# Paired score tiles and split normalisation in attention, feed-forward weights on the GpSimd queue, layer norm issued earlier

### What does this kernel compute?

```python
def attn(x):                       # 32 query heads, 8 key/value heads, head dim 64
    q = (x @ Wq.T + bq) / 8        # k, v alike, 8 heads
    sim = q @ k.T + slope[g] * -abs(pos_i - pos_j)      # ALiBi, slope = 2**(-g/4)
    return (softmax(sim) @ v) @ Wo.T
def ffn(x):                        # hidden 8192
    hidden = silu(x @ W1.T) * (x @ W3.T)
    return fwht(hidden) @ W2.T     # Walsh-Hadamard transform over the hidden axis
x = x + layernorm(attn(layernorm(x)))
x = x + layernorm(ffn(layernorm(x)))
```

### What does the change do?

Attention handles two key tiles at once: two score matmuls fill a pair of banks, and one bias operation and one exponential work on 1024 columns (a last odd tile goes alone, so 3 operations each in place of 5 or 6). The normalisation of a head is split: weighted sum, reciprocal and broadcast stay two heads behind, the product and the final copy move to three heads behind. In p5 the loads of W1, W3 and W2 are issued by GpSimd in place of SyncE, and `ln2_stats(g + 1)` is issued ahead of `up(g)` in place of behind it.

```diff
-                    for idx, st in enumerate(sts):
-                        bk = k3 % 4
+                    while idx < len(sts):
+                        w = 2 if idx + 1 < len(sts) else 1
+                        bank0 = (kp % 2) * 2
...
+                        for q in range(w):
...
-                                    deps=[qtc_tok[c], qk_war.get(k3 - 4), t_kt_done, t_vo_done])
+                                        deps=[qtc_tok[c], qk_war.get(kp - 2), t_kt_done, t_vo_done]
+                                        if q == 0 else [],
+                                        inc=(q == w - 1))
...
-                                     E.scalar_tensor_tensor(ESTS[es][:, :], rb[:, u:u + 512],
-                                                            sp_, PA(b2), ALU.mult, ALU.add),
-                                     deps=[t_qk, stt_war.get(k3 - 4)])
+                                     E.scalar_tensor_tensor(
+                                         ESTS[es][:, 0:512 * w_],
+                                         bass.AP(rb, u, [[RW, 128], [-128, w_], [1, 512]]),
+                                         sp_, PSA[:, b0 * 512: b0 * 512 + 512 * w_],
+                                         ALU.mult, ALU.add),
+                                     deps=[t_qk, stt_war.get(kp - 3)])
...
                         if jg >= 2:
-                            p3_pvdiv(jg - 2)
+                            p3_pvd1(jg - 2)
+                        if jg >= 3:
+                            p3_pvd2(jg - 3)
...
-                    t_w1 = p.dma("sp", f"w1s{wsl}", W1B[wsl][:, :], w1tb[hb, :, :], deps=wfree)
-                    t_w3 = p.dma("sp", f"w3s{wsl}", W3B[wsl][:, :], w3tb[hb, :, :], deps=wfree)
+                    t_w1 = p.dma("pool", f"w1s{wsl}", W1B[wsl][:, :], w1tb[hb, :, :], deps=wfree)
+                    t_w3 = p.dma("pool", f"w3s{wsl}", W3B[wsl][:, :], w3tb[hb, :, :], deps=wfree)
...
-                    t_w2 = p.dma("sp", f"w2s{wsl}", W2PS[wsl][:, :],
+                    t_w2 = p.dma("pool", f"w2s{wsl}", W2PS[wsl][:, :],
...
             for g_ in range(N5):
+                if g_ + 1 < N5:
+                    ln2_stats(g_ + 1)
                 up(g_)
                 if g_ + 1 < N5:
-                    ln2_stats(g_ + 1)
                     ln2_apply_tr(g_ + 1, dwn_ev.get((g_ - 1, 1, 7)), up_last[g_])
```

More of the change, by code:

```diff
@@ L52 @@
 B3F_COLS = 7744 + 2048
-EST0, RCF0, BC0, TMP0 = 0, 2048, 2560, 3072
+EST0, RCF0, BC0, TMP0 = 0, 3072, 7744, 8768
 def stiles_for_chunk(c):
@@ L473, in build @@
                 RBF = BIG2[0:1, 26240:26752]
-                ESTS = [B3F[:, EST0 + i * 512: EST0 + (i + 1) * 512] for i in range(4)]
+                ESTS = [B3F[:, EST0 + i * 1024: EST0 + (i + 1) * 1024] for i in range(3)]
                 RCF = B3F[0:1, RCF0:RCF0 + 512]
@@ L492, in p3_qse @@
                 def p3_qse(c, j, jg):
-                    k3 = st3["k3"]
+                    kp = st3["k3"]
                     sts = stiles_for_chunk(c)
@@ L499, in p3_qse @@
                     t_exp_last = None
-                    for idx, st in enumerate(sts):
-                        bk = k3 % 4
[L502 to L508, removed]
-                                    deps=[qtc_tok[c], qk_war.get(k3 - 4), t_kt_done, t_vo_done])
-                        qtc_reader[c] = t_qk
-                        t_stt = p.op("dve", lambda E, b2=bk, u=u0, sp_=slope, es=esl:
-                                     E.scalar_tensor_tensor(ESTS[es][:, :], rb[:, u:u + 512],
-                                                            sp_, PA(b2), ALU.mult, ALU.add),
-                                     deps=[t_qk, stt_war.get(k3 - 4)])
-                        qk_war[k3] = t_stt
-                        t_exp = p.op("act", lambda E, ii=idx, es=esl, b3=pb:
-                                     E.activation(b3[:, ii * 512:(ii + 1) * 512], ESTS[es][:, :], AF.Exp),
@@ new lines, in p3_qse @@
+                    idx = 0
+                    while idx < len(sts):
+                        w = 2 if idx + 1 < len(sts) else 1
+                        bank0 = (kp % 2) * 2
+                        t_qk = None
+                        for q in range(w):
+                            st = sts[idx + q]
+                            t_qk = p.op("pe", lambda E, s=sg, hh=h, ss=st, b2=bank0 + q, jj=j, qb=c % 2:
+                                        E.matmul(PA(b2),
+                                                 KTv[s:s + 64, (hh // 2) * 2048 + ss * 128: (hh // 2) * 2048 + (ss + 1) * 128],
+                                                 qtc_ap(qb, tau(jj), s, s + 64),
+                                                 start=True, stop=True),
+                                        deps=[qtc_tok[c], qk_war.get(kp - 2), t_kt_done, t_vo_done]
+                                        if q == 0 else [],
+                                        inc=(q == w - 1))
+                        qtc_reader[c] = t_qk
+                        u0 = 1920 + c * 512 - sts[idx] * 128
+                        esl = kp % 3
+                        t_stt = p.op("dve", lambda E, b0=bank0, u=u0, sp_=slope, es=esl, w_=w:
+                                     E.scalar_tensor_tensor(
[4 more added lines that the diff above has]
+                                     deps=[t_qk, stt_war.get(kp - 3)])
+                        qk_war[kp] = t_stt
+                        t_exp = p.op("act", lambda E, ii=idx, es=esl, b3=pb, w_=w:
+                                     E.activation(b3[:, ii * 512: ii * 512 + 512 * w_],
+                                                  ESTS[es][:, 0:512 * w_], AF.Exp),
@@ L518, in p3_qse @@
                                      deps=[t_stt, pv_war.get(jg - NPB)])
-                        stt_war[k3] = t_exp
+                        stt_war[kp] = t_exp
                         t_exp_last = t_exp
-                        k3 += 1
-                    st3["k3"] = k3
+                        kp += 1
+                        idx += w
+                    st3["k3"] = kp
                     head_meta[jg] = (c, j, t_exp_last)
-                def p3_pvdiv(jg):
+                BCS2 = [B3F[0:64, BC0 + i * 512: BC0 + (i + 1) * 512] for i in range(2)]
@@ L526, in p3_pvdiv, with p3_pvd1 @@
+                def p3_pvd1(jg):
                     c, j, t_exp_last = head_meta[jg]
@@ L553, in p3_pvdiv, with p3_pvd2 @@
                     t_bce = p.op("act", lambda E, jj2=j2:
-                                 E.activation(BCS, PSB[0:64, 1024 + jj2 * 512: 1024 + jj2 * 512 + 512],
+                                 E.activation(BCS2[jj2], PSB[0:64, 1024 + jj2 * 512: 1024 + jj2 * 512 + 512],
                                               AF.Identity),
-                                 deps=[t_bc, mul_war.get(jg - 1)])
+                                 deps=[t_bc, mul_war.get(jg - 2)])
                     bce_war[jg] = t_bce
+                def p3_pvd2(jg):
+                    c, j, _ = head_meta[jg]
+                    j2 = jg % 2
                     t_mul = p.op("dve", lambda E, jj2=j2:
-                                 E.scalar_tensor_tensor(TMP, BCS, 1.0,
+                                 E.scalar_tensor_tensor(TMP, BCS2[jj2], 1.0,
                                                         PSB[0:64, jj2 * 512: jj2 * 512 + 512],
                                                         ALU.bypass, ALU.mult),
-                                 deps=[t_bce, bv_war.get(jg - 1)])
+                                 deps=[bce_war[jg], bv_war.get(jg - 1)])
                     mul_war[jg] = t_mul
@@ L587, in build @@
                         if jg >= 2:
-                            p3_pvdiv(jg - 2)
+                            p3_pvd1(jg - 2)
+                        if jg >= 3:
+                            p3_pvd2(jg - 3)
                         jg += 1
-                p3_pvdiv(jg - 2)
-                p3_pvdiv(jg - 1)
+                p3_pvd1(jg - 2)
+                p3_pvd2(jg - 3)
+                p3_pvd1(jg - 1)
+                p3_pvd2(jg - 2)
+                p3_pvd2(jg - 1)
                 t_attn_done = [bv_war[jg - 1], bv_war[jg - 2]]
```

### What does the profiler show before the change?

How to read it: one execution, slowest core, us unless ns; L and a number is a source line. 1 busy time by engine, 2 the same in 40 slices (tenths; PEclk the granted TensorE clock), 3 DMA queues, 4 the chain that set the end, 5 groups by cost and what they waited for, 6 DMA issues and landing times.

```text
span 12432.4 us, 99429 instructions; the slowest of 8 cores (12314.3 to 12432.4 us)
## 1 busy us (share of the span) xinstructions
PE 8607.0 (69%) x34560; PEld 3515.0 (28%) x34560; DVE 3668.7 (30%) x4739; ACT 2254.5 (18%) x3607; POOL 939.9 (8%) x1828
## 2 busy tenths in 40 slices
PE   3450029555554855555898787988879878798797
PEld 0110014111122411111343343443434334343343
DVE  4550032666644256664301111011110111101101
ACT  0000020444433034443200110001100011000100
POOL 0117714000000300000000000000000000000000
PEclk9999999555566965555899998998989999899888
DMA  8549944000023310002434434444343443444334
GB/s 177 134 124 96 99 82 60 16 7 7 0 73 123 47 28 7 7 0 48 149 152 134 154 137 147 155 134 152 140 151 151 135 155 138 147 156 132 145 118 133
DMA packets 563096, 1291.19 MB, mean 104 GB/s; under 512 B 132402, under 2 KB 304434, under 8 KB 472498
## 3 DMA queue, kind: packets, MB, share of 16 engines
q1 hardware_dynamic: 308146, 1108.55, 25.6%
q0 software_dynamic: 254464, 176.28, 12.6%
HBM read 1276.18 MB, written 218.10 MB: 120 GB/s over the span
## 4 chain that ended last, share of the span: by engine, by line
PE 45%; DVE 3%; DMA 3%; ACT 2%; issue 1%; DVEq 0%; POOL 0%; SPq 0%; ACTq 0%; POOLq 0%
PE PSA L754 15%; PE PSA L748 15%; PE PSA L789 7%; PE PSB L789 7%; DVE B3F L201 1%; DMA B3B<-w2pt 1%; PE PSA L620 1%; PE PSB L620 1%; DMA BIG<-w3tb 1%; DVE BIG L804 1%; DVE B3F L830 1%; DMA B3F<-xmid 1%; ACT B3F L207 1%; ACT B3F L204 1%; ACT B3F L824 1%
## 5 line engine op out<-in xcount | busy, mean ns | idle before, releaser
L748 PE MATMUL PSA<-BIG 128*128 128x512 bf16 x8192 | 3163.9, 386 | 417.6 <-DMA BIG<-w1tb 415.8
L754 PE MATMUL PSA<-BIG 128*128 128x512 bf16 x8192 | 3162.9, 386 | 13.8 <-DMA BIG<-w3tb 13.8
L763 DVE TENSOR_TENSOR BIG<-B3F,PSA 128x512 bf16<-128x512 f32 x512 | 351.7, 687 | 3372.6 <-ACT B3F L760 3372.6
L748 PEld LDWEIGHTS PSA<-BIG 128*128 128x128 bf16 x8192 | 812.7, 99 | 1421.8 <-issue 558.9
L789 PE MATMUL PSA<-B3B,BIG 128*128 128x512 bf16 x4096 | 1083.0, 388 | 74.5 <-DVE BIG L804 41.0
L754 PEld LDWEIGHTS PSA<-BIG 128*128 128x128 bf16 x8192 | 812.8, 99 | 1019.2 <-issue 155.7
L789 PE MATMUL PSB<-B3B,BIG 128*128 128x512 bf16 x4096 | 1075.9, 386 | 0.0
L543 DVE RECIPROCAL B3F<-PSB 1x512 f32<-1x512 f32 x256 | 858.1, 3352 | 237.9 <-PE PSB L535 237.9
L549 PE MATMUL PSB<-BIG,ones 1*64 1x512 bf16 x256 | 153.7, 600 | 1108.7 <-ACT BIG L545 1108.7
L760 ACT ACTIVATE B3F<-PSA 128x512 f32<-128x512 f32 x512 | 305.8, 597 | 3247.2 <-PE PSA L748 3184.8
L512 DVE SCALAR_TENSOR_TENSOR B3F<-rb,PSA 128x512 f32<-128x512 bf16 x1408 | 860.9, 673 | 53.3 <-PE PSA L505 51.7
(11 more groups left out here) (83 smaller groups left out, 5874.8 us busy)
## 6 DMA issues: line engine op xcount, KB each, us to landing
BIG<-w1tb SPq DMA_DIRECT2D x256, 1024.0 KB, 4.8
BIG<-w3tb SPq DMA_DIRECT2D x256, 1024.0 KB, 7.0
B3B<-w2pt SPq DMA_DIRECT2D x1024, 256.0 KB, 2.7
B3F<-xin SPq DMA_DIRECT2D x64, 1024.0 KB, 6.7
B3F<-xmid SPq DMA_DIRECT2D x64, 1024.0 KB, 6.9
BIG<-w2t POOLq DMA_DIRECT2D x64, 512.0 KB, 7.7
ubuf<-BIG SPq DMA_DIRECT2D x64, 512.0 KB, 3.7
BIG<-ubuf POOLq DMA_DIRECT2D x128, 256.0 KB, 4.3
```

Source lines behind the costliest of these rows:

```text
L748: E.matmul(PA(b2), W1B[s][:, d * 256 + h2 * 128: d * 256 + h2 * 128 + 128], XN2T[:, d * 512:(d + 1) * 512], start=(d == 0), stop=(d == NT ...
L754: E.matmul(PA(b2), W3B[s][:, d * 256 + h2 * 128: d * 256 + h2 * 128 + 128], XN2T[:, d * 512:(d + 1) * 512], start=(d == 0), stop=(d == NT ...
L763: E.tensor_mul(hidT[:, h2 * 512:(h2 + 1) * 512], SIL1, PA(b2)),
```

### What were the times without the change?

| what | value |
|---|---|
| profiled execution, its time | 12434.14 us |
| span of its slowest core | 12432.4 us |
| TensorE matmul busy | 8607.0 us, 69% |
| VectorE busy | 3668.7 us, 30% |
| ScalarE busy | 2254.5 us, 18% |
| mean granted TensorE clock, dies 0 and 1 | 0.837, 0.844 |
| L512 bias on VectorE, 1408 times | 860.9 us busy, 673 ns each |
| L543 reciprocal on VectorE, 256 times | 858.1 us busy, 3352 ns each |
| L760 Silu on ScalarE, 512 times | 305.8 us busy, 3247.2 us idle before it, most of it for L748 |
| L748 first matmul of `up`, idle before it | 417.6 us, of that 415.8 us for the load of w1tb |

### What happened to the run time?

Change in run time: +1.4%.

The changed kernel is slower: on the same chips its time is 1.0137 of that of before, 95% interval [1.0083, 1.0191], or about 170 us of 12,400. The medians over every run, 12988.56 us (29 runs, changed) and 13050.65 us (26 runs, before), are no measure of the change, for in many executions of either kernel the cores of a die run at a lower granted clock and take longer, and ratios and stage lengths here are taken where they do not. The prediction was 12900 us, 60 us faster than before.

The account below looks back on a forecast made before the run. Attention was taken as bound by an 11.0 us per-head loop across VectorE, ScalarE and TensorE, p5 by TensorE's waits. Terms -100 - 200 + 45 + 200 = -55 us took 12960 to 12900 us, 8 in 10 between 12550 and 13250.

Parts of the forecast that it names:

- attention: Attention stages: paired key tiles and the product leaving the loop save 0.4 us per head, 100 us over 256 heads.
- transposes no longer behind a layer norm: p5, before the next group's transposes: early ln2_stats removes some 28 us of TensorE's 32 us wait, 200 us over seven groups.
- start of the hidden stages: p5: Silu waits behind ln3 and ln2_stats; 10 us lost in each of seven groups, 25 won in the last, 45 net.
- W2 loads: p5 W2 passes: GpSimd's loads miss the 3.45 us allowance, stalling 0.6 us per three steps, 341 times, costing 200 us.
- Pairing leaves the elements and removes fixed cost: Attention loop of a head: pairing keeps the elements but cuts fixed cost, part of the 0.4 us less per head.
- The product leaves the loop, but the next scores still stand behind the broadcast: Attention loop of a head: product moves out, next scores still wait on TensorE; part of the 0.4 us per head.

### Why was the prediction wrong?

Two parts of the change made the kernel slower, and by the lengths of the stages it would not have been slower without either of them. The cause that the forecast missed, and the larger one, is the paired score tiles: with the split normalisation alone the two attention stages lasted 2533.7 us, with pairing on top of it 2767.3, before the change 2695.2. So pairing cost 234 us, and attention as a whole lost 72 us where 100 were to be won. The other cause was in the forecast: issued by GpSimd, a W2 load lands 3.6 us after the matmul that frees its buffer in place of 2.9, and with three buffers the two W2 passes of a group take 258.7 us in place of 234.7 (means of the eight groups on core 0), 192 us in all. With these loads alone given back to SyncE, the changed kernel took 0.9961 of the time before; with the pairing undone as well cores 0 to 3 took 0.98 of it.

The sum by stages, as forecast and as measured:

| term | forecast | measured |
|---|---|---|
| attention | -100 us | +72 us |
| transposes no longer behind a layer norm | -200 us | -206 us (7 times 29.4) |
| start of the hidden stages | +45 us | +103 us |
| W2 loads | +200 us | +192 us |
| sum | -55 us | +161 us |

The second and third rows take one middle group for all. Over every group of core 0 they come to -202 and +106 us, and the sum to +168 us. That is a ratio of 1.0135 on 12,400 us, and the measured one is 1.0137, so the four terms account for the time.

- **"Pairing leaves the elements and removes fixed cost", 0.4 us less per head, 100 us in all: wrong, and the step that turned the sign.** The fixed cost does go (835.3 us of bias operations in place of 860.9). But I counted how long an operation takes and not when it may start and what it frees. Four score banks are two pairs. A pair can't be read until both its matmuls are done and frees its banks only after 1.2 us, and TensorE makes the scores, the weighted sum and the broadcast in order. A head of six tiles took 11.21 us with both, 10.24 us with the split and tiles one by one, and 11.02 us before the change. With -100 us in this row the measured sum would be about -10 us.
- **"The product leaves the loop, but the next scores still stand behind the broadcast": right, and undervalued.** With the split alone the two stages got 161 us shorter: VectorE does its 0.68 us product while the other engines prepare the next scores, where it used to stand between them and the bias operations.
- **The W2 loads as the danger, 200 us, since a freed buffer must be full again within 3.45 us (two steps of 1.73): right as a danger, and right in size partly by luck.** The forecast put the load between SyncE's 2.7 us and 4.3 us, the median of GpSimd's loads of the same size elsewhere in the kernel, and said that with a landing within 3.4 us the loss would not come. GpSimd's W2 loads landed 3.1 us after their issue (median of core 0, SyncE's before 2.8), within that bound, and the loss came all the same. What was left out is the time ahead of the issue: GpSimd began it 0.54 us after the freeing matmul had ended, SyncE 0.08 us after it (medians of core 0). Together that is 3.6 us in place of 2.9, over the allowance. The 4.3 us belonged to loads of 64 partitions and did not come. A fourth buffer, with the loads still late, brought the passes back to 235.5 us. The Trainium skill, page "DMA: Bandwidth & Descriptors", section "Specifications", gives a first byte after about 1 us on GpSimd's path and about 0.6 us on that of SyncE and ScalarE. No run here shows the first byte; from issue to landing this trace has GpSimd's loads 0.3 us behind, the same way.
- **The transposes, 28 us in each of seven groups: right**, 40.5 us before and 11.1 after.
- **"About 45 us lost net" at the start of the hidden stages: right in mechanism, too small.** It is +19.5 us for the first, +18.0 for each of six, -24.2 for the last, 103 us. (The first is read with the W2 loads on SyncE's queue, 463.3 us in place of 443.8, for in the changed kernel's trace core 0 ran that stage at a granted clock of 0.84.) In ScalarE's order Silu stands behind both layer norms, and the second is longer than the 30 us I gave it, since its first load stands on SyncE's queue behind the last store of the first. The chain of waits of the changed kernel at such a start (core 0; start us, us, what):

```profile
8097.81 2.30 DVE B3F L853
8100.17 0.34 SPq L103
8100.61 7.11 DMA B3F<-xmid
8107.81 2.30 DVE B3F L201
...
8114.54 2.10 ACT B3B L717
8116.76 6.80 DMA B3F<-xmid
8123.66 2.30 DVE B3F L201
...
8137.43 1.96 issue
8139.39 1.28 ACT L783
8140.68 0.61 ACT B3F L783
```

The first layer norm ends at 8100.1 us and Silu starts at 8140.7: 40.6 us, of which 13.9 are two loads of `xmid` on the path, in a group whose hidden stage had begun at 8054. So the step was 10.6 us longer than forecast, and a group lost 18.0 us in place of 10. That the two loads are the reason is likely by this chain, but no run left them out, and none has the early layer norm without the W1 and W3 loads on GpSimd's queue.

The range, 12550 to 13250 us, stood around a median of two runs that were 367 us apart, and it holds the measured median of 12988.56 us without saying anything of the change. The sign was lost by a single term, that of attention.

### What carries over to other kernels?

Before making an operation twice as wide, look at what it waits for and what it frees: with four buffers between two engines, pairs leave a handover of depth two, and the fixed time saved (25.6 us of VectorE here) can be far less than the waits that come in (234 us of attention on top of the split). A load into one of n buffers must land within n-1 steps, counted from the instruction that frees the buffer and not from the issue (3.6 us here where the issue rows say 3.1). Compare that with the allowance before moving a load to another queue, and if it is short by tenths of a microsecond, add a buffer or leave the queue alone. Work moved off one engine's gap lands in the order of another: moving the layer norm saved 206 us before the transposes, and 103 us were lost at the starts of the hidden stages, though W1 now came early.

### What did the hardware show?

- After an instruction of TensorE had freed a buffer, SyncE's queue began the next load 0.08 us later and GpSimd's 0.54 us later (medians of core 0 over the W2 passes). Of the 0.7 us by which GpSimd's W2 loads were later, 0.3 lie behind the issue and the rest ahead of it, where the landing times of the page do not show them. (The ends of matmuls are modelled in the profile, for both kernels alike.)
- The idle rows do not hold all that a wait costs. In the W2 passes the late loads added 25.3 us to a group, and 11.0 of them (238.37 against 227.39) appear as busy time of TensorE, with the same 1024 matmuls and the same granted clock of 0.98. A matmul's row lasts 0.38 us and four in a row take 1.03 us, so in a row each covers the last 0.16 us of the one before; at a break that part stands uncovered. In this group 34 matmuls before and 101 after start more than 0.30 us behind the one ahead of them; an estimate from these figures is 67 times 0.16 us, 11 us. The ends of matmuls are modelled in the profile, so only the length of the whole stretch is sure.
- 128x1024 bias operations over two PSUM banks, with overlapping rows of a bf16 table as second input, took about 1.22 us each and single ones 0.61 us in a row. Three double ones took 3.69 us with pairing alone and six single ones 3.66 us before: in a row of back-to-back operations a double width saved nothing.
